# Attention and routed FFN over 32 tiles: stacked queries go through DRAM, and one transposition of probabilities is issued ahead of the output's

**Profile.** The page is one execution under the profiler, slowest core; times in us unless marked ns, Lnnn a source line. Parts: engine busy times, 40 slices in busy tenths (PEclk is TensorE's granted clock), DMA queues, the critical chain, the costliest instruction groups (busy, mean ns, idle before and its releaser), DMA issues.

```text
span 1621.5 us, 44215 instructions
## 1 busy us (share of the span) xinstructions
PE 1475.2 (91%) x15805; PEld 1034.7 (64%) x15805; DVE 1164.0 (72%) x2434; ACT 843.8 (52%) x1736; POOL 595.9 (37%) x543
## 2 busy tenths in 40 slices
PE   2555899999999999999999999999999999999777
PEld 2545666677767666677767666777677666777433
DVE  6666677787787777777777777777777777876553
ACT  4156755555555555555555555555555555555420
POOL 3124633343443433333433433433434333433220
PEclk9776999999999999999999999999999999999889
DMA  9433466555555665556555655655555655554530
GB/s 367 141 78 88 106 147 124 128 136 129 126 133 127 145 139 126 126 129 137 120 134 129 148 127 127 137 128 131 125 133 136 146 126 126 134 121 107 99 72 26
DMA packets 463370, 209.33 MB, mean 129 GB/s; under 512 B 420283, under 2 KB 444987, under 8 KB 461660
## 3 DMA queue, kind: packets, MB, share of 16 engines
q1 hardware_dynamic: 463324, 208.72, 55.2%
HBM read 66.01 MB, written 16.78 MB: 51 GB/s over the span
## 4 chain that ended last, share of the span: by engine, by line
PE 25%; issue 22%; DVE 19%; ACT 10%; POOL 9%; DMA 8%; SPq 6%; POOLq 1%; ACTq 0%; DVEq 0%
PE lin L522 17%; DMA pt<-wkv_raw 7%; ACT wkv_raw L1210 6%; SPq L450 5%; POOL wkv_raw L1396 4%; POOL ctx_l L1436 3%; PE lin L537 3%; DVE score_max L847 3%; DVE exp_bias L852 3%; DVE b_space L875 2%; PE turn L504 2%; DVE k_stack L899 2%; ACT wkv_raw L1198 2%; DVE xn L830 1%; ACT qf_h L1232 1%
## 5 line engine op out<-in xcount | busy, mean ns | idle before, releaser
L1210 ACT ACTIVATE wkv_raw<-scores,exp_bias,exp_scale 128x128 f32<-128x128 f32 x1024 | 383.9, 456 | 424.8 <-DVE exp_bias L852 424.1
L1396 POOL TENSOR_TENSOR wkv_raw<-wkv_raw 128x512 f16<-128x512 f32 x256 | 297.4, 1162 | 734.8 <-ACT wkv_raw L1198 734.6
L537 PE MATMUL lin<-xt_h,wq_space 128*128 128x128 f16 x4096 | 382.0, 221 | 0.9 <-DVE wq_space L751 0.9
L522 PE MATMUL lin<-wo_space,wkv_raw 128*128 128x512 f16 x1536 | 367.4, 383 | 2.8 <-DMA wkv_raw<-b_space 2.8
L537 PE MATMUL lin<-xt_l,wq_space 128*128 128x128 f16 x2048 | 368.1, 221 | 0.0
L537 PEld LDWEIGHTS lin<-xt_h,wq_space 128*128 128x128 f16 x4096 | 320.5, 99 | 1.9 <-DVE wq_space L751 1.2
L522 PEld LDWEIGHTS lin<-wo_space,wkv_raw 128*128 128x128 f16 x1536 | 142.2, 98 | 151.3 <-issue 6.0
L852 DVE TENSOR_SCALAR exp_bias<-score_max,exp_scale 128x4 f32<-128x4 f32 x256 | 203.6, 795 | 33.5 <-POOL exp_scale L1384 5.2
L537 PEld LDWEIGHTS lin<-xt_l,wq_space 128*128 128x128 f16 x2048 | 203.0, 99 | 0.0
L522 PE MATMUL lin<-b_space 128*128 128x512 f16 x768 | 187.7, 385 | 1.4 <-DVE b_space L837 1.4
L522 PE MATMUL lin<-a_space 128*128 128x512 f16 x768 | 183.6, 383 | 3.3 <-DVE a_space L837 2.6
(11 more groups left out here) (137 smaller groups left out, 2403.6 us busy)
## 6 DMA issues: line engine op xcount, KB each, us to landing
x_in<-x SPq DMA_DIRECT2D x32, 512.0 KB, 4.1
ctx_raw<-ctx_t SPq DMA_DIRECT2D x32, 512.0 KB, 3.9
qt<-qf_h SPq DMA_DIRECT2D x512, 32.0 KB, 1.9
wq_space<-x SPq DMA_DIRECT2D x31, 512.0 KB, 3.6
out<-wo_space SPq DMA_DIRECT2D x31, 512.0 KB, 2.9
qt<-qf_l SPq DMA_DIRECT2D x256, 32.0 KB, 2.4
wq_space<-wq SPq DMA_DIRECT2D x4, 1024.0 KB, 10.2
wo_space<-wo SPq DMA_DIRECT2D x4, 1024.0 KB, 9.7
```

The costliest lines, as they stand in the source:

```text
L522: m = pe.matmul(lin[b][:, :], lhs[:, k, :], rhs[:, block, :], start=(k == 0 and n == 0), stop=(k == last and n == 2))
L537: m = pe.matmul(dst, w[:, KT * h + n, e * P:(e + 1) * P], t[:, n, :], start=False, stop=(n == KT - 1 and p == 2))
L1210: e = act.activation(probs[:, g % 2, head], scores[g % 2][:, head], ACT.Exp, bias=exp_bias[:, g % 2, j:j + 1], scale=exp_scale[:, 0:1])
L1396: pool.tensor_tensor(p_l[par], probs[:, par, :], p_h[par], ALU.subtract).then_inc(p_lo, 1)
```

**Starting point.**

- median of 3 runs: 1621.11 us (1617.21 to 1624.74)
- the profiled execution: 1623.61 us, span 1621.5 us, granted TensorE clock 0.965 of full
- PE busy: 1475.2 us (91%)
- DVE / ACT / POOL busy: 1164.0 (72%) / 843.8 (52%) / 595.9 us (37%)
- DMA queue of SyncE: 463,324 packets, 208.72 MB, 55.2% of 16 engines
- copies of queries into `qt`: 768 of 32 KB each, 1.9 to 2.4 us from issue to landing
- probability transpositions: 256, 3.1 us from issue to landing

**Task.**

```python
# x: (32, 128, 1024), ctx: (32, 128, 1024); 32 query heads in groups of 4, 8 key/value heads, 32 per head
h = layernorm(x)
Q = h @ Wq + bq; K = ctx @ Wk + bk; V = ctx @ Wv + bv
w = softmax(Q K^T / sqrt(32)); y = w V            # per batch row of 128 tokens
x = x + y @ Wo + bo
h = layernorm(x)
gate = softmax of the 16 largest of (h @ Wr^T) @ keys^T, zero elsewhere      # 64 experts
x = x + ((h @ A^T) * gate, rank 8 each) @ B^T * 2
```

**Change tried.** Two things change in the order and kind of DMAs.

1. The queries of a tile are written by one DMA for each half of the heads (high and low part together) to a scratch buffer in DRAM, `q_kept`, and read back by three DMAs for each half, one per slot of the stack. That is 8 DMAs a tile where there were 24. The reads of a half wait for its write, and `qf` may be overwritten once the write has landed. The write waits for the low part as well as the high one. The reads of the first half are issued together after the transposition of head 4, those of the second half at the start of the next iteration, ahead of the transposition of head 0.
2. The transposition of head 1's probabilities is issued ahead of the two transpositions of the attention output; before, it came behind them.

```diff
-        qf_h, qf_l = (sb(f"qf_{p}", [P, KV_HEADS, P], F16) for p in "hl")
+        qf = sb("qf", [P, 2, KV_HEADS, P], F16)
+        qf_h, qf_l = (qf[:, n, :, :] for n in range(2))
+        q_kept = nc.dram_tensor("q_kept", [2, 2, GROUP, DH, GROUP, P], F16, kind="Internal").ap()
...
-            def stack_queries(i, on, h, slot):
-                groups = slice(4 * h, 4 * h + 4)
-                if slot == 0:
-                    sp.wait_ge(q_hi, 2 * on["a"] + h + 1)
-                    sp.sem_inc(sync_at, 1)
-                    if not isinstance(i, int) or i > 0:
-                        sp.wait_ge(s_ready, 8 * on["a"] - 4 + 4 * h)
-                    sp.sem_inc(sync_at, 1)
-                if slot == 1:
-                    j = i if h == 0 else i - 1
-                    sp.wait_ge(*emptied(j, f"Q{h}"))
-                    sp.sem_inc(sync_at, 1)
-                for src in ((qf_h, qf_l, qf_h)[slot],):
-                    for j in range(GROUP):
-                        sp.dma_start(qt[DH * slot:DH * (slot + 1), j, groups, :], src[DH * j:DH * (j + 1), groups, :]).then_inc(
-                            q_stacked[h], 16)
+            def write_queries(i, on, h):
+
+                tile = on["a"]
+                if not isinstance(i, int) or i > 0:
+                    sp.wait_ge(q_stacked[h], 48 * tile)
+                sp.sem_inc(sync_at, 1)
+                sp.wait_ge(*emptied(i, f"Q{h}"))
+                sp.sem_inc(sync_at, 1)
+                sp.dma_start(q_kept[h].rearrange("s j d g t -> (j d) s (g t)"),
+                             qf[:, :, 4 * h:4 * h + 4, :].rearrange("p s g t -> p s (g t)")).then_inc(q_written[h], 16)
+
+            def stack_queries(tile, h):
+
+                sp.wait_ge(q_written[h], 16 * tile + 16)
+                sp.sem_inc(sync_at, 1)
+                if not isinstance(tile, int) or tile > 0:
+                    sp.wait_ge(s_ready, 8 * tile - 4 + 4 * h)
+                sp.sem_inc(sync_at, 1)
+                for slot, part in enumerate((0, 1, 0)):
+                    sp.dma_start(qt[DH * slot:DH * (slot + 1), :, 4 * h:4 * h + 4, :],
+                                 q_kept[h, part].rearrange("j d g t -> d j g t")).then_inc(q_stacked[h], 16)
...
                 if "b" in on:
-                    stack_queries(i, on, 1, 1)
+                    stack_queries(on["b"], 1)
                 turn_probs(on, 0)
-                if "b" in on:
-                    stack_queries(i, on, 1, 2)
+                turn_probs(on, 1)
                 if "c" in on:
                     sp.wait_ge(o_hi, on["c"] + 1)
...
                     for src, dst in zip(o_parts(i), (ot_h, ot_l)):
                         sp.dma_start_transpose(dst[:, :, :], src).then_inc(ot_turned, 16)
-                turn_probs(on, 1)
                 turn_probs(on, 2)
                 if "a" in on:
-                    stack_queries(i, on, 0, 0)
+                    write_queries(i, on, 0)
                 if at(i, 0):
-                    stack_queries(i, on, 0, 1)
-                    stack_queries(i, on, 0, 2)
+                    stack_queries(on["a"], 0)
...
                 turn_probs(on, 3)
-                if "a" in on and not at(i, 0):
-                    stack_queries(i, on, 0, 1)
                 turn_probs(on, 4)
                 if "a" in on and not at(i, 0):
-                    stack_queries(i, on, 0, 2)
+                    stack_queries(on["a"], 0)
...
                 if "a" in on:
-                    stack_queries(i, on, 1, 0)
+                    write_queries(i, on, 1)
                 turn_probs(on, 7)
...
-                    pe.wait_ge(q_stacked[g // 4], 192 * on["b"] + 192)
+                    pe.wait_ge(q_stacked[g // 4], 48 * on["b"] + 48)
...
-                    act.wait_ge(q_stacked[h], 192 * on["a"])
+                    act.wait_ge(q_written[h], 16 * on["a"])
```

More of the change, by code:

```diff
@@ L233, in xattn_ffn_kernel @@
         xn_hi, xn_lo, xt_turned, sync_at = (sem(n) for n in ("xn_hi", "xn_lo", "xt_turned", "sync_at"))
-        q_stacked = [sem(f"q_stacked{n}") for n in range(2)]
+        q_stacked, q_written = ([sem(f"q_{w}{n}") for n in range(2)] for w in ("stacked", "written"))
         lin_ready, lin_free = ([sem(f"lin_{w}{n}") for n in range(3)] for w in ("ready", "free"))
```

**Outcome.** The edit saved 1.0% of the run time.

The changed kernel took 1603.76 us (median of 4 runs, 1602.36 to 1604.32), the kernel before in the same runs 1619.26 us (1617.21 to 1624.74). The ratio is 0.9897 with a 95% interval of 0.9873 to 0.992: about 1% or 13 to 21 us faster, where 33 us was forecast.

The account below looks back on a forecast made before the run. TensorE was taken to bound the steady iterations, with one hole in each behind the DMA queue. Of up to 40.1 us, 33 was booked and nothing for fewer DMA issues: 1621 - 33 = 1588 us, between 1573 and 1611.

Parts of the forecast that it names:

- TensorE has one hole an iteration, before the value matmul, and its cause is the order in the queue: At the value matmul, TensorE waits on head 1's transposition queued behind the output's two; 1.25 us an iteration.
- The queue time of the copies and the trip through DRAM count for nothing: DMA queue: 24 issues removed, 14.6 us a tile, 8 added; no gain booked, DRAM trip has most of an iteration's slack.
- the case that was feared: 128 KB reads ahead of head 0's transposition delay heads 0 and 1, 2 us an iteration, about 1645 us; slower: 0.06.
- The output's transpositions, issued later, cost nothing: DMA queue: the output's transpositions move back one issue, about 1.3 us; their reader comes much later, so no cost.
- Up to 40.1 us off, 33 after an allowance for the start, the end and hidden waits: TensorE's idle time before the value matmuls: all 40.1 us could go; 33 us taken, giving 1588 us.

**Why the prediction was right in direction and its gain half as large.**

The main cause of the outcome: the kernel got 1% faster (1619.26 to 1603.76 us) because the DMA transposition of head 1's probabilities no longer stands behind the two transpositions of the attention output in the one in-order DMA queue. This took 27.1 us of waiting off TensorE's value matmuls (40.1 to 13.0 us). It was not worth 27 us or more because TensorE, now earlier, met the next late producer some two microseconds on: the gated FFN activations ("gated z" below), 0.5 us an iteration and 13.8 us over the kernel. VectorE made them late because a small instruction ahead of them, the bias of head 3's exponential, ran as long as a GpSimd subtraction beside it.

- **"TensorE has one hole an iteration, before the value matmul, and its cause is the order in the queue."** Right. With that order changed alone and the queries still copied by 24 DMAs, the kernel took 1604.01 us, ratio 0.9898 (0.9878 to 0.9918), all that the whole change gives.
- **"The queue time of the copies and the trip through DRAM count for nothing."** Right, to within 0.3%. With the DRAM buffer alone and the old order the ratio was 0.9985 (0.9968 to 1.0001), and in the changed kernel no wait of TensorE for the queries appears. Issuing fell a lot, from 24 copies of 0.59 us to 8 DMAs of 0.4 us each a tile, that is from 14 to 3 us of a 46 us iteration, and 16.8 MB more were moved; neither lay on the path. The transpositions of probabilities landed 3.1 us (median) after issue in both, so the DRAM traffic did not slow them, and the case that was feared, slow reads that hold up heads 0 and 1 (about 1645 us), did not happen.
- **"The output's transpositions, issued later, cost nothing."** Nearly right: TensorE's wait for them went from 2.8 to 5.0 us over the kernel, all of it near the end. That their reader comes much later is only half the story, as VectorE's gated z must wait for their landing too; in the steady iteration read it started 2.5 us after it.
- **"Up to 40.1 us off, 33 after an allowance for the start, the end and hidden waits."** This is the step that was mis-sized: 15.5 us came. Two terms of it were wrong. First, of the 40.1 us only 22.3 lay in the steady part, 0.86 us an iteration and not the 1.25 that came from dividing the total by 32; 9.6 us lay in the start, where 9.3 are still there after, and 8.1 in the end, where 3.7 are. Second, the allowance for waits that were hidden was too small: 0.50 us an iteration came back at the transposition of the gated z. That left 0.36 us an iteration (45.84 to 45.48 us), 9 us of the 25 iterations measured. The other 6 us or so of the 15.5 lie in the start and the end. There TensorE's idle time fell by only 1.5 us in the profiled executions (the value matmuls' by 4.7 us, while others grew), and its busy time by 8.8 us with the granted clock of the single execution, so these runs do not settle how much of the 6 us is the change.
- **What would have shown it.** The trace of the kernel before had both numbers. In one iteration the gated z ended at 853.39 us and TensorE reached its transposition at 853.89, so it had 0.5 us of slack, while the hole to be closed in front of it was 1.25 us. Over the 26 iterations of the steady part the slack was 0.06 to 0.53 us, 0.37 us on average, and an iteration became 0.36 us shorter: closing the hole was worth the slack behind it, not the hole.

What sets the time of the gated z was tested. VectorE's bias of head 3 needs 0.23 us where no long GpSimd instruction runs beside it, but took 2.10 us while GpSimd's 2.14 us subtraction ran, and ended with it. Cutting that subtraction in two shortened the bias to 1.11 us and took the changed kernel from 1604 to 1584.77 us; moving TensorE's transposition of the gated z one step later, so that it does not meet it late, gave 1585.59 us. In both the wait was gone from the steady part. The Trainium skill, "SBUF — State Buffer", section "Who interferes with whom", says that VectorE in a two-port mode and GpSimd contend for one pair of ports, and that whoever issues first has it for the whole instruction while the other is blocked entirely. By that rule a tiny VectorE instruction costs the rest of GpSimd's long one, and the trace agrees: it started 0.07 us after GpSimd's and ended 0.02 to 0.03 us after it, with either length of GpSimd's (2.14 and 1.16 us). Which mode that VectorE instruction ran in is not seen in any row here.

So the forecast of about 1588 us is nearly the time with this hole and the next one closed (1585 to 1586 us), but it is not what the change does alone, and that it lies so near is luck: the forecast did not know of the second hole.

**What to carry to other kernels.**

Before booking a wait of the busiest engine as gain, list in the trace the next few instructions of that engine that depend on others, and the slack of each: here the gain ended at the slack of the next one, and one number in the schedule freed the rest. In a queue that issues in order, put a DMA whose data is ready ahead of one that still waits; fewer and larger DMAs were worth nothing here, as the queue's time was off the path. Divide a wait by iterations only after taking it from the steady stretch alone. And compare the spans of two profiled executions only next to their granted clocks.

**What the runs showed of the hardware that was not expected.**

- A VectorE tensor_scalar on 128x4 float32 values lasted from 0.23 us to 2.10 us, and wherever it was long in the iterations read its end followed, by 0.02 to 0.03 us, that of a GpSimd instruction beside it (2.14 or 1.16 us long for the same head, 2.34 and 2.35 us for two others). With the long GpSimd instruction cut in two, the VectorE instruction ended with the first half, which was worth about 19 us of 1604.
- A hole in TensorE's work cost about 0.25 us more than the idle time shown for it: without the wait of 0.50 us for the gated z an iteration took 44.72 us and not 45.48.
- Issuing a DMA between SBUF regions of 32 partitions, 32 KB, took SyncE's queue 0.59 us (median), and issuing one of 128 KB from DRAM into 32 partitions 0.42 us, with 2.9 us to landing against 1.9 to 2.4.
